# Steady loop of the second step: ACT and POOL slots in another order, and the last norm's scale made per output group

### Which function is being tuned?

```python
h = relu(layernorm(x))
S = adj + eye(n);  Rf = S / rowsum(S);  Rb = S / colsum(S)[:, None]
Xf = Xb = Xa = h;  Z = 0
for s in range(2):
    logits = (Xa @ W1[256,64]) @ W2[64,64] @ (Xa @ W3[256,64]).T      # 2048 x 2048
    # nucleus cut: sort each row, keep the largest probabilities until their sum passes 0.9
    A = softmax(where(kept, logits, -inf))
    Xf = Rf @ Xf;  Xb = Rb @ Xb;  Xa = A @ Xa
    Z = Z + Xf @ U1[s] + Xb @ U2[s] + Xa @ U3[s]
Y = h + Z
out = x + layernorm(Y) * gamma + beta
```

### What was edited?

In step 1's loop ACT's order per iteration n was: evaluation 2 (tile n - 2), evaluation 1 (n - 1), two copies of turned probabilities, exponentials (n), two copies, evaluation 0 (n), norm pieces. It becomes: evaluation 0 (n - 1), evaluation 2 (n - 2), exponentials (n), the Relu half of evaluation 1 (n - 1), two copies, the Sign half, two copies, norm pieces. POOL's order was: bracket 0, norm pieces, bracket 2, `grow`, bracket 1, `judge`, `first_guess`. It becomes: norm scales (in four or five iterations only), bracket 0, bracket 2, `grow`, `judge`, `first_guess`, bracket 1. The division of the row sum by -256 moves from POOL into ACT's summing pass, and variance, root and shift are made on POOL for all tiles of an output group in one go; ACT then normalizes that group's tiles one behind the other.

```diff
@@ -54,6 +54,7 @@
 OUT_ROWS = ((0, 4), (4, 8), (8, 12), (12, 15), (15, 16))
 FLAG_ROUND = 11
+LAST_OF = [last for _, last in OUT_ROWS]
...
@@ -510,18 +509,15 @@
                 if live(n):
                     first_guess(0, n)
                     add_columns(n)
-            def set_mean(a):
-                pool.wait_ge(y_summed, a + 1)
-                pool.tensor_scalar(mean[:, a:a + 1], y_sum[:, a:a + 1], -1.0 / D, None, ALU.mult).then_inc(mean_set, 1)
-
-            def set_scale(a):
-
-                col = slice(a, a + 1)
-                pool.wait_ge(y_squared, a + 1)
+            def set_scales(n):
+
+                first, last = OUT_ROWS[n]
+                cols = slice(first, last)
+                pool.wait_ge(y_squared, last)
                 seq.settle()
-                seq.step(pool.tensor_scalar(sq_sum[:, col], sq_sum[:, col], 1.0 / D, LN_EPS, ALU.mult, ALU.add))
-                seq.step(pool.tensor_tensor(rstd[:, col], sq_sum[:, col], power[:, 0:1], ALU.pow))
-                pool.tensor_tensor(sq_sum[:, col], mean[:, col], rstd[:, col], ALU.mult).then_inc(scale_set, 1)
+                seq.step(pool.tensor_scalar(sq_sum[:, cols], sq_sum[:, cols], 1.0 / D, LN_EPS, ALU.mult, ALU.add))
+                seq.step(pool.tensor_tensor(rstd[:, cols], sq_sum[:, cols], power[:, 0:last - first], ALU.pow))
+                pool.tensor_tensor(sq_sum[:, cols], mean[:, cols], rstd[:, cols], ALU.mult).then_inc(scale_set, 1)
 
             scale_y(0)
             scale_y(1)
@@ -558,22 +554,20 @@
             judge(1, 1)
             bracket_guess(1, 3)
             for n in range(5, NT + 8):
+                if n - 7 in LAST_OF:
+                    set_scales(LAST_OF.index(n - 7))
                 if live(n - 1):
                     bracket_guess(0, n - 1)
-                if live(n - 7):
-                    set_mean(n - 7)
-                if live(n - 8):
-                    set_scale(n - 8)
                 if live(n - 2):
                     bracket_guess(2, n - 2)
                 if live(n):
                     grow(1, n)
-                if live(n - 1):
-                    bracket_guess(1, n - 1)
                 if live(n - 3):
                     judge(1, n - 3)
                 if live(n):
                     first_guess(1, n)
+                if live(n - 1):
+                    bracket_guess(1, n - 1)
 
         @block.tensor
         def _(pe):
@@ -1063,18 +1057,28 @@
             def sum_rows(a):
                 act.wait_ge(acc_read, NT + a + 1)
                 wait(act, y_summed, a)
-                nc.scalar.activation(y_junk[:, 0, :], hy[:, a, :], ACT.Copy, accum_out=y_sum[:, a:a + 1], saturate=False).then_inc(y_summed, 1)
+                nc.scalar.activation(y_junk[:, 0, :], hy[:, a, :], ACT.Copy, scale=-1.0 / D, accum_out=mean[:, a:a + 1], saturate=False).then_inc(y_summed, 1)
 
             def sum_squares(a):
-                act.wait_ge(mean_set, a + 1)
+                act.wait_ge(y_summed, a + 1)
                 wait(act, y_squared, a)
                 nc.scalar.activation(y_junk[:, 1, :], hy[:, a, :], ACT.Square, bias=mean[:, a:a + 1],
                                      accum_out=sq_sum[:, a:a + 1], saturate=False).then_inc(y_squared, 1)
 
-            def normalize(a):
-                act.wait_ge(scale_set, a + 1)
-                nc.scalar.activation(hy[:, a, :], hy[:, a, :], ACT.Identity, bias=sq_sum[:, a:a + 1],
-                                     scale=rstd[:, a:a + 1]).then_inc(y_normed, 1)
+            def normalize(n):
+                first, last = OUT_ROWS[n]
+                act.wait_ge(scale_set, n + 1)
+                for a in range(first, last):
+                    nc.scalar.activation(hy[:, a, :], hy[:, a, :], ACT.Identity, bias=sq_sum[:, a:a + 1],
+                                         scale=rstd[:, a:a + 1]).then_inc(y_normed, 1)
+
+            def last_norm(n):
+                if n - 7 in LAST_OF:
+                    normalize(LAST_OF.index(n - 7))
+                if live(n - 7):
+                    sum_squares(n - 7)
+                if live(n - 6):
+                    sum_rows(n - 6)
 
             exponentials(1, 0)
             copy_means(1)
@@ -1110,29 +1114,25 @@
             for j in range(4):
                 copy_pt(NT, j)
             exponentials(1, 5)
-            evaluate(0, 4)
             for n in range(5, NT + 8):
                 a = n - 4
+                if live(n - 1):
+                    evaluate(0, n - 1)
                 if live(n - 2):
                     evaluate(2, n - 2)
+                if n > 5 and live(n):
+                    exponentials(1, n)
                 if live(n - 1):
-                    evaluate(1, n - 1)
+                    relu_sum(1, 1, n - 1)
                 if live(a):
                     copy_pt(NT + a, 0)
                     copy_pt(NT + a, 1)
-                if n > 5 and live(n):
-                    exponentials(1, n)
+                if live(n - 1):
+                    sign_sum(1, 1, n - 1)
                 if live(a):
                     copy_pt(NT + a, 2)
                     copy_pt(NT + a, 3)
-                if live(n):
-                    evaluate(0, n)
-                if live(n - 8):
-                    normalize(n - 8)
-                if live(n - 7):
-                    sum_squares(n - 7)
-                if live(n - 6):
-                    sum_rows(n - 6)
+                last_norm(n)
 
         @block.vector
         def _(dve):
```

More of the change, by code:

```diff
@@ L199, in gnn_kernel @@
         expo, _ = sb("expo", [P, STEPS])
-        rowsum, o = sb("rowsum", [P, NT])
-        y_sum = at("y_sum", [P, NT], F32, o)
+        rowsum, _ = sb("rowsum", [P, NT])
         sq_sum, _ = sb("sq_sum", [P, NT])
@@ L222, in gnn_kernel @@
         x_again_loaded, stored = sem("x_again_loaded"), sem("stored")
-        y_summed, mean_set, y_squared, scale_set, y_normed = (sem("y_summed"), sem("mean_set"), sem("y_squared"),
-                                                              sem("scale_set"), sem("y_normed"))
+        y_summed, y_squared, scale_set, y_normed = sem("y_summed"), sem("y_squared"), sem("scale_set"), sem("y_normed")
         s_loaded = [sem("s_loaded0"), sem("s_loaded1")]
```

### What did one profiled run look like?

One profiled execution on the slowest core, in us unless ns is written; L12 is line 12 of the kernel. 1 busy time (PEld: TensorE's weight loads), 2 busy tenths in 40 slices (PEclk: granted clock), 3 DMA queues, 4 the chain that ended last, 5 costly groups with the idle time before them and its releaser, 6 DMA issues. The chain is left out here.

```text
span 999.9 us, 14247 instructions
## 1 busy us (share of the span) xinstructions
PE 837.7 (84%) x4326; PEld 701.5 (70%) x4326; DVE 754.1 (75%) x1966; ACT 553.9 (55%) x745; POOL 557.0 (56%) x1440
## 2 busy tenths in 40 slices
PE   0887999999999989899694888887789888879993
PEld 0776887878788878698684777666577666658772
DVE  6768899899989987343756887697878768779753
ACT  3365666666666663358654746557665655763203
POOL 3025445654566452156877577787777778776103
PEclk9977999999999999989897999998899888889997
DMA  5049667757776760000000412222211120722301
GB/s 177 1 139 282 175 216 200 237 184 217 204 232 191 201 195 6 1 1 1 1 1 1 178 75 85 86 85 84 86 50 44 76 85 9 256 85 76 114 22 43
DMA packets 25300, 109.99 MB, mean 110 GB/s; under 512 B 2944, under 2 KB 10880, under 8 KB 19072
## 3 DMA queue, kind: packets, MB, share of 16 engines
q1 hardware_dynamic: 22912, 92.23, 25.5%
q0 software_dynamic: 2304, 16.78, 8.7%
HBM read 73.35 MB, written 35.65 MB: 109 GB/s over the span
## 5 line engine op out<-in xcount | busy, mean ns | idle before, releaser
L1009 ACT COPY pt<-trp 128x512 f32<-128x512 f32 x128 | 72.3, 588 | 221.1 <-PE trp L780 195.0
L989 ACT ACTIVATE junk<-e,tr 128x2048 fp8e4<-128x2048 f32 x64 | 128.1, 2002 | 71.1 <-POOL tr L431 44.5
L794 PE MATMUL ms<-xa,pt 128*128 128x256 f32 x512 | 136.4, 420 | 33.1 <-ACT pt L1009 33.1
L794 PEld LDWEIGHTS ms<-xa,pt 128*128 128x128 f32 x512 | 104.7, 213 | 51.6 <-issue 37.0
L997 ACT ACTIVATE junk<-e,tr 128x2048 fp8e4<-128x2048 f32 x64 | 128.2, 2003 | 4.6
L794 PE MATMUL ms<-hy,pt 128*128 128x256 f32 x512 | 115.9, 379 | 0.8 <-ACT pt L1009 0.8
L1254 DVE SCALAR_TENSOR_TENSOR win<-e,tr 128x1024 f32<-128x1024 f32 x64 | 82.5, 1289 | 45.1 <-POOL tr L310 43.8
L1265 DVE MAX8 cand<-win 128x8 f32<-128x128 f32 x512 | 105.3, 279 | 2.2
L794 PEld LDWEIGHTS ms<-hy,pt 128*128 128x128 f32 x512 | 94.8, 190 | 13.4 <-issue 1.2
L780 PE MATMUL trp<-ident,e 128*128 128x128 f32 x512 | 75.2, 288 | 25.9 <-DVE p_inv L1393 24.4
L746 PE MATMUL acc<-h_split,st_hi 128*128 128x512 f32 x256 | 96.1, 414 | 0.0
(11 more groups left out here) (229 smaller groups left out, 2119.5 us busy)
## 6 DMA issues: line engine op xcount, KB each, us to landing
s_rows<-in_adj_dram SPq DMA_DIRECT2D x16, 1024.0 KB, 8.8
st_store<-st_hi SPq DMA_DIRECT2D x32, 512.0 KB, 3.1
st_store<-st_lo SPq DMA_DIRECT2D x32, 512.0 KB, 4.1
colacc<-in_adj_dram POOLq DMA_DIRECT2D x16, 1024.0 KB, 11.1
st_even<-st_store SPq DMA_DIRECT2D x8, 2048.0 KB, 8.1
st_odd<-st_store SPq DMA_DIRECT2D x8, 2048.0 KB, 8.1
x_in<-in_x_dram SPq DMA_DIRECT2D x2, 1024.0 KB, 7.1
x_again<-in_x_dram SPq DMA_DIRECT2D x1, 2048.0 KB, 11.7
```

The lines of the kernel that those rows point to most:

```text
L794: last = nc.tensor.matmul(ms[:, 0:D], pt[:, j % 2, b, :], rhs[:, i, :], start=(i == 0), stop=(i == NT - 1))
L989: nc.scalar.activation(junk[:, :], e[:, k, :], ACT.Relu, bias=tr[:, k, 0:1], scale=-1.0, accum_out=gs[:, k, 0:1], saturate=False).then_inc ...
L1009: nc.scalar.copy(pt[:, j % 2, :, :], trp[j % 2][:, :]).then_inc(pt_copied, 1)
```

### What were the times without the change?

| | |
|---|---|
| time, median of 3 runs | 1004.78 us (1003.75 to 1005.34) |
| profiled execution | 1003.5 us, span 999.9 us |
| granted TensorE clock | 0.935 of full speed over the span |
| PE busy | 837.7 us (84%), 4326 instructions |
| DVE busy | 754.1 us (75%), 1966 |
| ACT busy | 553.9 us (55%), 745 |
| POOL busy | 557.0 us (56%), 1440 |
| 760 to 820 us: PE, DVE, ACT, POOL busy | 49.89, 46.10, 36.34, 44.23 us of 60 |

### What was predicted before the run?

The prediction took step 1's lap as bound by POOL's list plus its wait for evaluation 0. Ten laps save 41 us and the end 4 us: 1004.8 - 45 = 960 us, range 947 to 977.

### Faster or slower?

Faster: a run takes 3.1% less time than it did.

The changed kernel takes 972.4 us (median of 4, 970.88 to 977.43) against 1004.47 us before, a ratio of 0.9689 (95% interval 0.9653 to 0.9725). The profiled span is 969.0 us, 30.9 us less. The forecast was 960 us with a range of 947 to 977.

The account below looks back on a forecast made before the run.

Parts of the forecast that it names:

- The loop is POOL's list plus one evaluation.: Step 1's steady loop before: a 29.3 us lap is POOL's own list, 25.0 us, plus 4.26 us idle for evaluation 0.
- POOL's list is then about 23.7 us, and a lap takes 25.2 us.: Step 1's loop after: POOL's list about 23.7 us, DVE's 23.4 us, neither floor fully reached, so 25.2 us a lap.
- the path over two laps: Step 1's loop: search, maximum, mask, copies, evaluation 0, brackets 0 and 2 add up to some 49 us, 24.7 a lap.
- 4.1 us a lap, ten laps, 41 us.: Step 1's loop, first guess of tile 5 to that of tile 15: 4.1 us saved per lap, 41 us in all.
- After the laps DVE sets the pace, unchanged.: After the first guess of tile 15: DVE sets the pace at 22 us a tile, with no change.
- 4 us at the end.: Very end, ACT's four rounds of sum, mean, squares and root: one root for three tiles, no mean on POOL, 4 us off.
- ACT's copies behind a Relu pass might hold TensorE back.: Strongest opposite case, step 1's loop: copies behind a Relu pass hold TensorE back 2 us more a lap; ten laps end at 1025 us.

### Why was the prediction right in its cause and missed part of its sum?

The main cause of the gain: in the steady loop POOL was the engine that everything waited for, and once a lap it stood idle for 4.26 us until ACT had evaluated the newest tile's first guess. Moving POOL's bracket 1 (its step from evaluation 1 to a better guess, for the tile ahead) behind the first guess gives it that work to do in the meantime. With that one call put back, everything else of the change left in, the kernel took 997.3 us against 972.4 us, the wait of 4.26 us was there again, and plain laps were 27.9 us instead of 24.1 to 24.6 us. The new order alone, with the norm as before, took 984.5 us against 1005.1 us; the changed norm alone took 996.0 us. The call moved by itself, with ACT's order as before, was not run.

- "The loop is POOL's list plus one evaluation." Right. A kernel with only the norm changed kept the wait of 4.26 us, and its plain laps were 27.8 to 28.1 us, which is the old 29.3 us less the norm's 1.4 us.
- "POOL's list is then about 23.7 us, and a lap takes 25.2 us." The list was right: in the changed kernel without the third round of cutting ties, which four tiles need, the lap averages 24.4 us (219.8 / 9) with 0.7 us of POOL idle in it. Plain laps of the changed kernel, 24.1 to 24.6 us, are shorter than the 25.2 us forecast. Whether the path over two laps, which the forecast put at 24.7 us a lap, is what holds the lap above POOL's 23.7 us was not tried.
- "4.1 us a lap, ten laps, 41 us." This is the term that was mis-sized. From the first guess of tile 5 to that of tile 15, the ten laps that it speaks of, it was 291.2 us before and 261.7 us after: 29.5 us, 3.0 us a lap. Three of these laps hold a tile that needs a third round of cutting ties, for which DVE branches to a block of code at the end of its program; that holds up the tile's mask by 5.6 us. Before, DVE waited 3.4 to 6.3 us for POOL in laps without such a tile and at most 0.5 us in laps with one, so the delay was hidden: leaving the third round out of the kernel before changed 1005.3 us to 1004.4 us. After, DVE's wait is 0.7 to 1.9 us, so the delay goes on through TensorE's transposes, which wait 6.9 us for the mask, and ACT's copies into POOL: such laps take 28.9 to 29.3 us between DVE's row maxima, against 24.1 to 24.6 us for plain ones, and two of the laps behind them 25.9 us. Leaving the third round out of the changed kernel took it from 972.4 to 948.9 us and the ten laps from 261.7 to 245.1 us, 5.5 us for each of the three tiles. I had read the lap from two clean laps of the trace and multiplied it; the rows of the third round (a `ties` of 128x8) stood in other laps. A smaller part of the miss is that the first two laps before were 27.9 and 28.1 us and not 29.3 us, because POOL had only one norm piece of 0.24 us to do in them and not yet the 1.4 us a lap of later.
- "After the laps DVE sets the pace, unchanged." Only in part. From the first guess of tile 15 to the last mask it was 76.6 us before and 82.0 us after, because the fourth tile with a third round lies there; without that round the changed kernel needs 76.5 us. In the kernel before that tile cost nothing (76.7 us without the round), because POOL's bracket 2 still held up one of DVE's searches in that stretch, by 6.63 us when the round is left out: there POOL and not DVE set the pace. On the other side stand 4.5 us by which tile 5's first guess comes earlier after the change (588.8 against 584.3 us), which the sum did not have; in the changed order it no longer stands behind bracket 1 in POOL's list. No run splits off what that is worth, and kernels with the same code up to that place differ by 2.9 us.
- "4 us at the end." 2.4 us were measured, in the full change (43.4 to 41.0 us from the last mask) and with the norm alone (41.0 us); with the order alone it stayed 43.3 us. The chain through mean, root and shift did get shorter, and that took 3.8 us off what follows DVE's first step of the end, but the four normalizes of a group stand together ahead of that step and take 1.5 us longer.
- "ACT's copies behind a Relu pass might hold TensorE back." Not in plain laps. In the laps with a third round of cutting ties something near it happens in the other direction: the copies wait 8.4 us for TensorE's transposes, and the Sign pass behind them, for which POOL waits, comes that much later.

That the time fell inside the range was partly luck: two misses of the laps went against each other. The allowance of 25.2 us a lap was too large (24.5 us with the third round left out, some 7 us over ten laps), which made up for a part of the 16.6 us that the third round cost in three of the laps. With the third round out of both kernels the change is worth 55.6 us (1004.4 to 948.9 us), more than the 45 forecast; with it in, 32 us.

### What carries over to other kernels?

When one engine's list and one of its waits add up to the lap, look for work of that engine that does not depend on what it waits for, and put it into the wait; one call moved was worth 25 us here, with the rest of the change in place. Before a saving is multiplied by the laps, list all laps: a branch that the data take in some of them, harmless while another engine sets the pace, becomes the longest path once that engine is faster. And a piece that is batched moves its wait to the place where the batch stands in the list: at the end of the lap's list it may be free, at its head it holds up all that follows.

### What did the runs show of the hardware?

Going to a block of code placed at the end of the program cost DVE 4.41 us of idle time and 1.02 us on the way back, against 1.10 us where it stayed; with a row maximum of 2.27 us ahead, 1.98 us were seen, which fits the rest lying under the row maximum. The Trainium skill, "Runtime: NRT & Kernel Launch", section "Instruction fetch mechanics", says that a taken branch whose target is outside the window of fetched pages has to fetch the target first; this case agrees: the DMA queue of kind "instruction" (q14) moved 48 packets in the changed kernel and 40 with the third round left out, 49 and 41 in the kernel before, so the four tiles that went to the block brought 8 packets.

POOL's one-column operations are not always short. These rows are from POOL's timeline and then DVE's of the changed kernel:

```profile
756.30 0.37 POOL L299 TENSOR_SCALAR lo<-tr,guess_pad,lo 128x1 f32<-128x1 f32 x1
756.65 2.51 POOL L301 TENSOR_SCALAR hi<-tr,guess_pad,hi 128x1 f32<-128x1 f32 x1
...
759.49 0.37 POOL L301 TENSOR_SCALAR hi<-tr,guess_pad,hi 128x1 f32<-128x1 f32 x1
```

```profile
754.25 2.28 DVE L1370 MATCH_REPLACE8 e<-ties,e 128x2048 f32<-128x2048 f32 x1
756.56 2.35 DVE L1391 SCALAR_TENSOR_TENSOR e<-e,t_star 128x2048 f32<-128x2048 f32 x1
```

The operation that began while DVE ran its two-input mask (756.56 to 758.91 us) took 2.51 us, the same operation after it 0.37 us, and none was stretched during the pass of MATCH_REPLACE8 ahead of it. From 590 to 860 us both kernels have ten such masks, and under each of them one operation of POOL is stretched: to 2.0 to 2.5 us before, to 2.3 to 2.5 us after, and to 1.7 to 1.8 us in the three laps where a tile needs a third round of cutting ties. So a part of POOL's 23.7 us is owed to DVE, and the reordering moved it to other operations of POOL and did not remove it. The Trainium skill, "SBUF — State Buffer", section "Who interferes with whom", says that a DVE instruction with two inputs in SBUF contends with a GpSimd instruction that reads SBUF; these rows agree.

The last thing that was not expected: TensorE also gained. The same stretch, 590 to 850 us, by windows, of the kernel before, the changed one, and the changed one without the third round of cutting ties (columns: stretch, us, busy us of PE, PEld, DVE, ACT and POOL with their instructions, granted clock, DMA share, GB/s):

```profile
590.00:850.00 260.00, 217.82 (x947) 176.34 (x945) 208.42 (x542) 159.99 (x198) 191.79 (x521) 0.90 0.19 66
```

```profile
590.00:850.00 260.00, 227.88 (x1051) 185.44 (x1050) 230.96 (x604) 177.65 (x225) 201.46 (x552) 0.94 0.25 91
```

```profile
590.00:850.00 260.00, 240.76 (x1102) 195.12 (x1101) 236.52 (x622) 186.95 (x236) 220.02 (x589) 0.96 0.27 99
```

The granted clock, a mean over the stretch, rises from 0.90 to 0.94 and 0.96 of full speed (2.4 GHz) as TensorE's busy time rises from 217.8 to 227.9 and 240.8 us of the 260. A matmul takes 0.230 us of busy time before (217.82 / 947), 0.217 us and 0.218 us after. The clock does not account for what the order brings: the kernels with the norm alone and with the order alone were granted the same 0.94 over the whole span and took 996.0 and 984.5 us.
